# A macaron block on one core: four first-FFN calls in a row, another order of the prologue, the low half of the matrix first

**Trace summary.** How to read it: one execution, slowest core, us unless ns; L and a number is a source line. 1 busy time by engine, 2 the same in 40 slices (tenths; PEclk the granted TensorE clock), 3 DMA queues, 4 the chain that set the end, 5 groups by cost and what they waited for, 6 DMA issues and landing times.

```text
span 880.7 us, 10845 instructions
## 1 busy us (share of the span) xinstructions
PE 712.3 (81%) x3665; PEld 334.9 (38%) x3667; DVE 569.3 (65%) x1252; ACT 361.5 (41%) x458; POOL 232.2 (26%) x618
## 2 busy tenths in 40 slices
PE   5899979799999999999999999999000006898785
PEld 2344434344545454544444444444000002444332
DVE  6788674485766657566665756655777787546542
ACT  6847843545444453535363635352000004455210
POOL 4023253324333232424241415150000003252200
PEclk9999999999999999999999999999555557999998
DMA  9485230524424352425262424231000004032231
GB/s 339 123 223 136 49 70 12 93 59 83 82 61 82 60 93 49 93 48 101 42 114 45 88 49 82 53 75 39 0 0 0 0 0 68 26 69 57 48 82 36
DMA packets 170523, 62.28 MB, mean 71 GB/s; under 512 B 163632, under 2 KB 163632, under 8 KB 170464
## 3 DMA queue, kind: packets, MB, share of 16 engines
q1 hardware_dynamic: 167952, 51.01, 28.9%
q0 software_dynamic: 2512, 10.55, 3.4%
HBM read 16.97 MB, written 4.19 MB: 24 GB/s over the span
## 4 chain that ended last, share of the span: by engine, by line
PE 57%; DVE 21%; issue 8%; POOL 5%; ACT 4%; DMA 3%; DVEq 1%; SPq 0%; POOLq 0%; ACTq 0%
PE ps L514 11%; PE ps L516 11%; PE ps L515 11%; PE ps L598 8%; PE ps L599 8%; PE ps L602 8%; DVE keep L1117 6%; ACT signs L772 3%; POOL small L431 1%; POOL small L429 1%; DVE mem L1137 1%; DVE mem L1086 1%; DVE small L1088 1%; DVE mem L1066 1%; DMA mem<-w_a 1%
## 5 line engine op out<-in xcount | busy, mean ns | idle before, releaser
L772 ACT ACTIVATE signs<-mem,small 128x1376 bf16<-128x1376 f32 x112 | 161.4, 1441 | 161.8 <-POOL small L431 136.8
L514 PE MATMUL ps<-w_u_hi,xt 128*128 128x512 f16 (+1 forms) x192 | 69.9, 364 | 121.1 <-DVE mem L1066 121.1
L598 PE MATMUL ps<-w_b_hi,pt_hi 128*128 128x512 f16 x256 | 98.5, 385 | 7.5 <-DMA pt_hi<-p_hi 6.4
L514 PE MATMUL ps<-w_a_hi,xt_f 128*128 128x512 f16 x256 | 100.3, 392 | 3.0 <-DVE routed L1036 2.2
L515 PE MATMUL ps<-w_a_hi,xt_f 128*128 128x512 f16 x256 | 100.0, 391 | 0.0
L516 PE MATMUL ps<-w_a_lo,xt_f 128*128 128x512 f16 x256 | 99.9, 390 | 0.0
L599 PE MATMUL ps<-w_b_lo,pt_hi 128*128 128x512 f16 x256 | 98.4, 384 | 0.0
L419 POOL TENSOR_SCALAR small<-small 128x1 f32<-128x1 f32 x16 | 22.6, 1413 | 256.8 <-ACT mem L784 236.3
L598 PE MATMUL ps<-w_d_hi,mem 128*128 128x512 f16 x176 | 68.6, 390 | 9.8 <-issue 5.5
L790 ACT ACTIVATE mem<-mem 128x1408 f16<-128x1408 f32 x16 | 22.0, 1373 | 128.1 <-DVE spare L1160 127.8
L514 PEld LDWEIGHTS ps<-w_u_hi,xt 128*128 128x128 f16 x192 | 19.1, 99 | 142.2 <-DVE mem L1066 121.8
(11 more groups left out here) (156 smaller groups left out, 1366.5 us busy)
## 6 DMA issues: line engine op xcount, KB each, us to landing
x<-x SPq DMA_DIRECT2D x14, 256.0 KB, 2.9
out<-x SPq DMA_DIRECT2D x14, 256.0 KB, 2.3
mem<-w_g POOLq DMA_DIRECT2D x4, 688.0 KB, 8.5
mem<-w_u POOLq DMA_DIRECT2D x4, 688.0 KB, 5.6
mem<-w_d POOLq DMA_DIRECT2D x5, 512.0 KB, 5.9
mem<-w_a SPq DMA_DIRECT2D x4, 512.0 KB, 6.2
mem<-w_b POOLq DMA_DIRECT2D x4, 512.0 KB, 6.6
pt_hi<-p_hi SPq DMA_TRANSPOSE x32, 3.2
```

The costliest lines, as they stand in the source:

```text
L514: pe.matmul(dst, x_hi, w_hi, start=start, stop=False)
L598: pe.matmul(dst, x_hi[:, c, :], hi[m.name][:, c, :], start=c == 0, stop=False)
L772: act.activation(signs[:, :], mags[t % 2], ACT.Sign, bias=thr, scale=-1.0, accum_out=bal).then_inc(counted, 1)
```

**Starting point.**

| what | before |
|---|---|
| median of the runs | 881.35 us (the others 881.34 and 2737.43) |
| profiled execution, own time | 882.88 us |
| profiled execution, span | 880.7 us |
| TensorE (PE) busy | 712.3 us, 81% |
| VectorE (DVE) busy | 569.3 us, 65% |
| ScalarE (ACT) busy | 361.5 us, 41% |
| GpSimd (POOL) busy | 232.2 us, 26% |
| granted TensorE clock, mean | 0.915 |

**Computes.**

```python
def ffn(x):                       # K=64 experts of rank 16, top 16
    scores = x @ Wr.T
    gates = softmax(top_k(scores, 16))       # scattered into G [N, 64]
    h = einsum('nd,krd->nkr', x, A)
    return 2.0 * einsum('nkr,kdr->nd', h * G[:, :, None], B)

def attn(x):
    s = silu(x @ w_gate.T)                   # [N, 1376]
    _, idx = top_k(-abs(s), 688)             # the 688 smallest magnitudes ...
    s = s.at[rows, idx].set(0.0)             # ... of each row become zero
    return (s * (x @ w_up.T)) @ w_down.T

x = x + 0.5 * ffn(layernorm(x))
x = x + attn(layernorm(x))
x = x + 0.5 * ffn(layernorm(x))
```

**Modification.** TensorE's order of the prologue becomes four calls of `experts` for tiles 0 to 3 (calls 1 and 3 in other PSUM banks), then the combinations; the orders of ScalarE, VectorE, GpSimd and SyncE follow. Tile 1 gets an order of its own. `two_turned`, which makes the combinations and the down projections, takes the low half of the matrix before the high one. Filler matmuls (`busy`) stand before two waits. `aim` makes its six steps with one instruction. `select` adds the element that equals the threshold to the balance (`rank2`) and no longer flags it.

```diff
+        def banks_of(k):
+            return WIDE + 1 if k in (1, 3) else EXP
...
-                for n, damp in enumerate(DAMP):
-                    link(pool.tensor_scalar(steps[:, n:n + 1], mag_sum, -SPACING / 2 * damp, None,
-                                            ALU.mult))
+                link(pool.tensor_scalar(steps[:, 0:len(DAMP)], step_parts[:, 0:len(DAMP)], mag_sum,
+                                        None, ALU.mult))
...
+            def busy(n):
+                for _ in range(n):
+                    pe.matmul(bank(COMB, P), ones[:, :], ones[:, :], start=True, stop=True)
...
                 if turn_of is not None:
+                    busy(12)
                     turn(turn_of)
-                if k:
-                    pe.wait_ge(routed_ready, k)
+                if k > 1:
+                    pe.wait_ge(routed_ready, k if k > LEAD - 1 else k - 1)
                 if fresh:
+                    busy(4)
...
             def two_turned(dst, m, chunks, x_hi, x_lo, x_lo_loaded, upto, fresh=False):
...
-                    pe.matmul(dst, x_hi[:, c, :], hi[m.name][:, c, :], start=c == 0, stop=False)
-                    pe.matmul(dst, x_hi[:, c, :], lo[m.name][:, c, :], start=False, stop=False)
+                    pe.matmul(dst, x_hi[:, c, :], lo[m.name][:, c, :], start=c == 0, stop=False)
+                    pe.matmul(dst, x_hi[:, c, :], hi[m.name][:, c, :], start=False, stop=False)
...
             experts(1, 0, fresh=True, turn_of=1)
-            experts(1, 1, norms_of=MB)
-            experts(1, 2, norms_of=MG)
+            experts(1, 1)
+            norms(MB)
+            experts(1, 2)
+            experts(1, 3)
+            norms(MG)
             combine(1, 0, fresh=True)
-            experts(1, 3)
             combine(1, 1)
             pe.wait_ge(scale_made, 4)
             norms(MU)
+            experts(1, 4)
+            pe.wait_ge(routed_ready, LEAD - 1)
             gates(0, fresh=True)
             combine(1, 2)
-            experts(1, 4)
             ups(0, fresh=True)
             combine(1, 3)
             pe.wait_ge(scale_made, 5)
-            norms(MD)
-            gates(1)
+            gates(1, norms_of=MD)
             combine(1, 4)
             pe.wait_ge(scale_made, 6)
-            ups(1)
-            sum_flags(0)
+            ups(1, flags_of=0)
...
             def select(t):
...
                 link(dve.max(cand8, masked[:, 0:I]))
-                link(dve.scalar_tensor_tensor(out=top_a, in0=evens, scalar=bal, in1=cand8,
+                link(dve.scalar_tensor_tensor(out=rank2, in0=cand8[:, 0:1], scalar=thr, in1=bal,
+                                              op0=ALU.is_equal, op1=ALU.add))
+                link(dve.scalar_tensor_tensor(out=top_a, in0=evens, scalar=rank2, in1=cand8,
                                               op0=ALU.is_equal, op1=ALU.mult, accum_out=kth))
                 link(dve.tensor_scalar(greater, cand8, kth, None, ALU.is_gt, ALU.add,
                                        accum_out=above))
-                link(dve.scalar_tensor_tensor(out=wrong, in0=above, scalar=2.0, in1=bal,
+                link(dve.scalar_tensor_tensor(out=wrong, in0=above, scalar=2.0, in1=rank2,
                                               op0=ALU.mult, op1=ALU.not_equal))
-                link(dve.scalar_tensor_tensor(out=wrong, in0=bal, scalar=15.0, in1=wrong,
-                                              op0=ALU.is_gt, op1=ALU.max))
                 if t:
                     dve.wait_ge(flag_summed, t)
-                dve.scalar_tensor_tensor(out=flag[:, 0:1], in0=cand8[:, 0:1], scalar=thr,
-                                         in1=wrong, op0=ALU.is_equal, op1=ALU.max
-                                         ).then_inc(flag_ready, 1)
+                dve.scalar_tensor_tensor(out=flag[:, 0:1], in0=rank2, scalar=15.0, in1=wrong,
+                                         op0=ALU.is_gt, op1=ALU.max).then_inc(flag_ready, 1)
...
             def tile(d):                       # VectorE
                 add_ffn(1, d + LEAD - 1)
...
+                if d == 1:
+
+                    add_down(d)
+                    norm_stats(3, d)
+                    add_ffn(3, d - 1)
+                    norm_apply(3, d)
+                    select(d + 1)
+                    silu(d + 2)
+                    mask(d + 1)
...
```

More of the change, by code:

```diff
@@ L184, in build @@
             col(n) for n in ("mag_sum", "step", "thr", "bal", "off", "far", "move"))
-        kth, above, wrong = col("kth"), col("above"), col("wrong")
+        rank2, kth, above, wrong = col("rank2"), col("kth"), col("above"), col("wrong")
         unscale_r, unscale_f, unscale_g, unscale_m = (
@@ L192, in build @@
         steps = sb("steps", [P, 8], F32)
+        step_parts = sb("step_parts", [P, 8], F32)
         square_sums = sb("square_sums", [P, 16], F32)
@@ L305, in turn_x, with turn_p_hi @@
                 sp.dma_start_transpose(dst[:, :, :], halves[j]).then_inc(xt_loaded[j], 16)
-            def turn_p(k):
+            def turn_p_hi(k):
                 if k >= 2:
@@ L311, in turn_p, with turn_p_lo @@
                 sp.dma_start_transpose(pt_hi[k % 2][:, :, :], p_hi[:, :]).then_inc(pt_hi_loaded, 16)
+            def turn_p(k):
+                turn_p_hi(k)
+                turn_p_lo(k)
+            def turn_p_lo(k):
                 sp.wait_ge(p_lo_ready, k + 1)
@@ L326, in tile @@
                 store(d - 1)
-                turn_v(d + 1)
-                turn_p(number[1, d + LEAD])
+                if d == 1:
+                    turn_p(number[1, d + LEAD])
+                    turn_v(d + 1)
+                else:
+                    turn_v(d + 1)
+                    turn_p(number[1, d + LEAD])
                 turn_x(2, d + 3)
@@ L343, in _ @@
             load_x(4)
-            turn_p(0)
+            turn_p_hi(0)
+            turn_x(1, 3)
+            turn_p_lo(0)
             load_x(5)
             load_x(6)
-            turn_x(1, 3)
             turn_p(1)
+            turn_p_hi(2)
+            turn_x(1, 4)
+            turn_p_lo(2)
             turn_x(2, 0)
-            turn_p(2)
-            turn_x(1, 4)
             turn_p(3)
@@ L363, in _ @@
             turn_x(2, 3)
+            turn_p(number[3, 0])
             turn_x(1, LEAD + 1)
             load_x(SLOTS - 1)
-            turn_p(number[3, 0])
             for d in range(1, FULL):
@@ L449, in _ @@
             pool.memset(ident, 0.0).then_inc(const_made, 1)
+            for n, damp in enumerate(DAMP):
+                link(pool.memset(step_parts[:, n:n + 1], -SPACING / 2 * damp))
             pool.wait_ge(const_made, 3)
@@ L468, in _ @@
                 load_w(MU, n)
+            rstd(1, 4)
             rstd(2, 0)
@@ L473, in _ @@
             load_w(MD, 1)
-            rstd(1, 4)
             rstd(2, 1)
@@ L481, in _ @@
             rstd(2, 2)
-            searches(0, 2, 3, 4, 5)
+            searches(0, 2, 3, 4)
             rstd(1, LEAD)
+            search(0, 5)
             aim(1)
@@ L559, in experts @@
                 k = number[j, t]
+                e = banks_of(k)
                 x_hi = [xt_f[k % 2][:, c, :] for c in range(DC)]
@@ L583, in experts @@
                         for o in range(2):
-                            mm = three(bank(EXP + o), MA, c, slice(o * BANK, (o + 1) * BANK),
+                            mm = three(bank(e + o), MA, c, slice(o * BANK, (o + 1) * BANK),
                                        x_hi[c], x_lo[c], c == 0, c == DC - 1)
@@ L612, in combine, with wide @@
                            16 * (k + 1), fresh).then_inc(combined, 1)
-            def wide(m, t, fresh=False, flags_of=None):
+            def wide(m, t, fresh=False, flags_of=None, norms_of=None):
                 xt = xt_2[t % 2]
@@ L619, in wide @@
                         sum_flags(flags_of)
+                    if norms_of is not None and o == BANK:
+                        norms(norms_of)
                     w = min(BANK, I - o)
@@ L626, in wide, with gates @@
                 return mm
-            def gates(t, fresh=False):
+            def gates(t, fresh=False, norms_of=None):
                 pe.wait_ge(xt_loaded[2], 16 * (t + 1))
@@ L631, in gates @@
                     pe.wait_ge(val_ready, t)
-                wide(MG, t, fresh).then_inc(gate_done, 1)
+                wide(MG, t, fresh, norms_of=norms_of).then_inc(gate_done, 1)
             def ups(t, fresh=False, flags_of=None):
@@ L658, in tile @@
                 gates(d + 2)
-                sum_flags(d + 1)
+                if d > 1:
+                    sum_flags(d + 1)
                 experts(1, d + LEAD)
-                ups(d + 2)
+                ups(d + 2, flags_of=d + 1 if d == 1 else None)
                 experts(3, d)
@@ L799, in tile @@
                 tanh(d + 2)
-                v_to_hi(d + 1)
+                if d > 1:
+                    v_to_hi(d + 1)
                 magnitude(d + 2)
@@ L804, in tile @@
                 p_to_hi(number[1, d + LEAD])
```

(168 more changed lines are left out.)

**Predicted.** TensorE bounds the kernel: it waits in the prologue and is never idle in steady tiles except one 118.9 us stall. 881.35 - 118.9 = 762.5, minus 6 for smaller waits = 756.5, say 756 us; range 744 to 770 us.

**After the run.** Faster: a run takes 15.2% less time than it did.

The kernel after takes 748.25 us (median; 747.43 to 749.5), the kernel before, on the same chip, 882.4 us. The ratio is 0.8484, with a 95% interval of 0.8463 to 0.8506: clearly faster. The forecast was 756 us, with a range of 744 to 770 us.

What follows compares the result with a forecast made beforehand.

Steps and rivals of the forecast that it cites:

- The large term: Before one steady tile's up projections: TensorE's 118.9 us stall on VectorE's fallback search, all on the path, goes: 881.35 to 762.5 us.
- The reason for the flag: In `select`, one of sixteen tiles: threshold equality, equal magnitudes around the wanted rank, or missed count; coincidences of equal values likelier.
- The second way out: In the combinations: another order of additions moves every magnitude's last bits, so a coincidence of equal values mostly will not return.
- The small term: First 200 us: new orders remove about half of TensorE's 11.6 us of waits, about 6 us.
- these 11.6 us: TensorE's waits in the first 200 us: 5.5 us before a combination's L598, 3.9 us transposed values, 2.2 us routing.
- Tile 1: The other order of steps in tile 1 moves work without adding much; no size of its own.
- The fillers: Filler matmuls move work without adding much; no size of their own.

**Why the prediction was right, and where a size was off.**

**The large term.** The prediction read a stall of TensorE of 118.9 us as a fallback search (`bisect`) that one flagged tile had set off, and said that the change would take it away whole, as all of it was on the path. This held. It is the main cause of the outcome: with the new `select` put alone into the kernel before, the time fell from 883.07 to 761.62 us, by 121.5 us, of the 134 us that the whole change brings. What the 118.9 us left out is the half clock behind the stall, about 1.5 us by the distances of the matmuls' starts; the prediction had no such term.

**The reason for the flag.** The prediction named three reasons, an element equal to the threshold, two equal magnitudes, a missed count, and held a coincidence of equal values to be the likeliest because only one of sixteen tiles was flagged. That argument was weak, as no row of a trace tells the reasons apart, so the right answer was in part luck. The runs sharpen it: the old and the new `select` flag differently only where a magnitude equals the threshold, and the new one alone, on unchanged data, let no search run. So it was the equality.

**The second way out.** The prediction said that the other order of additions moves the last bits of the magnitudes, so that a coincidence mostly wouldn't return. Low half first alone, with the old `select`, took 761.38 us without a search. The other direction agrees: the kernel after with the high half first took 749.62 us, the kernel after with the old `select` 744.43 us, both without a search. The two parts each suffice and aren't additive. One set of data can't show how often the reordering would bring a new coincidence elsewhere. By its code the new `select` no longer flags a row only because one magnitude equals the threshold, whatever the data; only this set was run.

**The small term, mis-sized.** The step that was off is "about half of these 11.6 us, about 6 us" for the new orders. Against the kernel before with the new `select` alone they brought 761.62 - 748.25 = 13.4 us. Three things were wrong in it. First, the three waits of the kernel before (5.5 us at issue, 3.9 us for a transpose, 2.2 us for routing) shrank to 0.6 us in the same 200 us rather than by half; against this, a wait for ScalarE in the prologue grew from 1.1 to 5.6 us. Over all waits, TensorE's idle time in the first 200 us fell by 182.56 - 173.48 = 9.1 us. Secondly, the waits were the whole account, and the clock behind them was left out: summed over stretches of 20 us, the part of full speed that was not granted came to 5.4 us before and 3.4 us after, so about 2.0 us more (an estimate from the granted clocks). Together that is 11.1 of the 13.2 us by which tile 7 comes earlier; the rest is not accounted for. Thirdly, the wait of 5.5 us was read as one of a combination. The operands of that matmul name the down weight: it was the first down projection that waited, and the 3.9 us for the transposed values belong to the second, not to the first. The sum does not depend on this.

By the traces, the first down projection begins 5.1 us earlier (118.84 against 123.92 us), the second 8.5 us earlier (152.71 against 161.19), and tile 7 gets its own 13.2 us earlier. How the gain divides between the orders of the engines, the second pair of PSUM banks and `aim` in one instruction was not tested. From tile 7 to the end of the span all of them together bring only 0.7 us (324.7 against 324.0 us, the first with the new `select` alone).

**Tile 1.** The prediction took the other order of tile 1 for a mere move of work. Behind the new prologue it isn't. With tile 1 in its old order the kernel after took 756.91 us, 8.7 us more. In its trace 7.2 us arise at this place: TensorE waits 4.52 us for VectorE's merge of the down projection and gets the lower clock right behind it (0.77 on the mean of the next 10 us). The new prologue without the new tile 1 gains 761.62 - 756.91 = 4.7 us over the new `select` alone; as the intervals of the two ratios to the kernel before touch (0.8536 to 0.8601 and 0.8596 to 0.8668), the size of this part is uncertain. The mis-sized term has the right sign, so the sum came out 7.75 us too high, inside the range.

**The fillers.** Said to add little; without them the kernel took 750.08 us, which can't be told from 748.25 us.

**What stays open.** One execution of the kernel before took 2737.43 us. That is 1855 us above its median of 882.4 us. By size it would be about 15 searches of 121.5 us, but there is no trace of that execution, so neither that searches took the time nor what would start them is shown.

**What to carry to other kernels.**

A rare fallback behind a data-dependent branch shows in the slices as one hole in all engines but one; name its line before anything else, because an exact equality in one of 16 tiles cost 121.5 us here, while all the rest of the change, the new orders of the prologue and tile 1 above all, gained 13.4 us. Handle an equality in the arithmetic rather than flag it, and compare kernels only after asking whether both ran the same branches: a change that touches nothing but rounding can turn such a branch on or off, as the order of two matmuls did here. When a prologue is shortened, look again at the first steady tile, since a wait of 1.3 us there was 4.5 us with the new prologue and the old order of tile 1.

**What the runs showed of the hardware that was not expected.**

A matmul order without any effect on speed moved the time by 121.7 us (883.07 to 761.38 us), through the last bits of its sums alone.

Sixteen filler matmuls in the prologue were not needed for the clock: the granted clock from 20 to 40 us was 0.91 in the kernel before, and 1.00 in the kernel after with and without them. From 60 to 80 us, behind the wait for ScalarE, it was 0.84 with them and 0.83 without.

A gap of only 4.5 us in TensorE's work (tile 1 in its old order) was followed by matmuls of 512 columns that start 0.43 us apart, as behind the stall of 118.9 us; in the kernel before, the gap of 3.9 us before the second down projection was too:

```profile
181.02 0.63 PE L535 MATMUL ps<-w_a_lo,xt_f 128*128 128x512 f16 x1
181.45 0.63 PE L533 MATMUL ps<-w_a_hi,xt_f 128*128 128x512 f16 x1
```

The Trainium skill (TensorE: Matmul & The Clock Gate, "Wait — 56ns, not 53.3ns?") gives 426.7 ns and 215.7 ns for the distance of such matmuls at the two levels; the 0.43 and 0.22 us of these traces agree.
